# A product that waits for the candidates, candidates formed between searches, and a copy given to ScalarE

## The chip, the cores and the metric

One core of one Trainium2 chip runs the kernel. The metric is the device time of one execution in microseconds (us). The engines are TensorE (PE in the profile; its weight loads PEld), VectorE (DVE), ScalarE (ACT), GpSimd (POOL) and SyncE (SP).

## The reference, cut to what matters

A decoder layer over 32 sequences of 56 tokens with 128 channels: self-attention, cross-attention over 1500 context rows, and a feed-forward layer that picks experts by product keys. The change is in the last of these alone:

```python
q = (xn @ w_q.T).reshape(b, s, 2, NH, KD).transpose(2, 0, 1, 3, 4)
sim = jnp.einsum('pbnhd,hkpd->pbnhk', q, keys_p)          # two lists of 32 scores for each of 8 heads
scores, idx = jax.lax.top_k(sim, K)                        # best 8 of each list
all_scores = (scores[0][..., :, None] + scores[1][..., None, :]).reshape(b, s, NH, K * K)
all_idx = (idx[0][..., :, None] * NK + idx[1][..., None, :]).reshape(b, s, NH, K * K)
sc, pk = jax.lax.top_k(all_scores, K)                      # best 8 of the sums
indices = jnp.take_along_axis(all_idx, pk, axis=-1)
hmid = jnp.einsum('bnd,bnhkd->bnhk', inputs, down[indices])
hmid = jax.nn.sigmoid(sc) * jax.nn.gelu(hmid, approximate=False)
return jnp.einsum('bnhk,bnhkd->bnd', hmid, up[indices])    # added to the residual rows
```

## The kernel before, in words

The two attentions take the first 302 us. The feed-forward layer then works on 1792 tokens as 7 duos (numbered 0 to 6) of two tiles of 128 tokens, t = 0 and t = 1. Each engine has its own program with waits on semaphores; the order of the instructions on an engine is the order in its code.

VectorE, `duo(i)` (line 944): `best_keys(i + 1, 0)`, `parts(i)`, `mark(i + 1, 0)`, `picks(i)`, `best_keys(i + 1, 1)`, `mark(i + 1, 1)`. `best_keys` finds the 8 largest of each list (16 MAX8, line 879), their places in the first lists (`places(0)`, 8 searches, line 875), adds the candidates (4 TENSOR_TENSOR from `val` to `cand`, line 886; only the 20 sums that can be among the best 8), finds the places in the second lists (`places(1)`), the 8 best candidates (line 893) and their places (line 900). `mark` compares these with a counter and writes `hit` (line 907; the array lies in the storage of `xn`, which is its name in the profile). `parts` (lines 914 to 916) splits the expert's number and weight of duo i; `picks` (lines 922 to 934) builds the one-hot matrices `b_hi`, `b_lo` and `pick_u`. The six duos 0 to 5 run in a loop of 3 passes of two; duos 2 and 4 begin a new pass.

GpSimd, `duo(i)` (line 364): `mix(i - 1)` multiplies the weights spread for duo i - 1 with its activations (two products, line 355; `act_w` lies in `x2`, `x` in the profile); `experts(i + 1, t)` turns the places into numbers of experts (`idf` and `cexp`, lines 332, 333 and 336, six small instructions) and then multiplies `hit` with them (one product, line 343); `residual(i)` (line 348) copies the residual rows of a duo to `x2s`, between the two calls of `experts`.

ScalarE, `duo(i)` (line 608): `mix_copies(i - 1)`, `normed`, `expert_copies(i)`, `weights`, `rows(i - 1)`, `first_u(i)`, `gelus(i)`, `normed`, `weights`.

TensorE, `duo(i)` (line 1293): a transpose of the weights, the key scores of the next duo, `expert_transposes(i)` (line 1263, from the products of GpSimd), `gather(i - 1)` (lines 1287 and 1290, from `x2s` and from what `mix` wrote), key scores, `hidden(i)` (line 1244, waits for the activations of ScalarE in its second half), and `spread(i)` (lines 1274 and 1275, waits for `picks(i)` and `first_u(i)`).

Lines that the steps below touch: 343 and 355 (GpSimd's products), 348 (the copies), 875, 879, 886, 893, 900 and 907 (VectorE's searches, candidates and marks), 915, 916, 924 and 931 (parts and picks), 589, 594 and 606 (ScalarE's rows, activations and first one-hot columns).

Of the kernel before, what the change touches and what calls it, by code (L numbers as in the profile page):

```python
# [17 lines left out]
ALU = mybir.AluOpType  # L18
# [7 lines left out]
NH, NK, TOPK = 8, 32, 8  # L26
# [69 lines left out]
def decoder_block(nc, x, zeros, ctx, pack_a, pack_b, pack_q, out):  # L96
    ca, na = columns(PACK_A)
    cb, nb = columns(PACK_B)
    with ExitStack() as stack:
# [119 lines left out]
        def bank(n, a=0, b=BANK):  # L219
# [8 lines left out]
            "ln_var ln_std ln_done t_psum t_copied q2_psum q2_copied q2_ready "  # L228
            "cT_psum0 cT_psum1 cT_a cT_d s2_psum m2_ready p2_ready p2T_psum p2T_a p2T_d o2_psum o2_ready o2T_psum oT_ready y2_psum x2_done "
            "bn_var bn_std bn_ready h_psum h_done iota_done "  # L230
            "xbn_ready sim_psum sim_read best_ready weight_ready index_ready hit_ready expert_ready "
            "x2s_ready ew_psum ew_copied ew_read eu8_ready first_u picks mix_psum bank_spread mix_copied mixed out_psum res_ready").split()}
        block = stack.enter_context(nc.Block())

# [37 lines left out]
        def _(pool):  # L272
# [53 lines left out]
                    pool.sem_inc(s["apart_pool"], 1)  # L326
                    nc.gpsimd.tensor_copy(q2[j], q2T[:, bass.ds((2 * i + 2 + j) * 128, 128)]).then_inc(s["q2_ready"], 1)  # L327

            def experts(i, t):
                pool.wait_ge(s["index_ready"], 2 * i + (t + 1))  # L330
                pool.sem_inc(s["apart_pool"], 1)
                ch.did(nc.gpsimd.tensor_scalar(idf[:, t, 0], idx[:, t, 0], float(NK), 0.0, ALU.mult, ALU.add))
                ch.did(nc.gpsimd.tensor_copy(idf[:, t, 1], idx[:, t, 1]))
                ch.wait()
                for a0, na_, nb_, at in SPANS:
                    ch.did(nc.gpsimd.tensor_tensor(
                        cexp[:, at:at + na_ * nb_, t, :].rearrange("p (a b) h -> p a b h", b=nb_),
                        idf[:, t, 0, :, a0:a0 + na_].rearrange("p h (a o) -> p a o h", o=1).to_broadcast([128, na_, nb_, NH]),
                        idf[:, t, 1, :, 0:nb_].rearrange("p h (o b) -> p o b h", o=1).to_broadcast([128, na_, nb_, NH]), ALU.add))
                ch.wait()  # L340
                pool.wait_ge(s["hit_ready"], 2 * i + (t + 1))
                h4 = hit[:, :, t, :].rearrange("p c (h k) -> p c h k", h=NH)
                nc.gpsimd.tensor_tensor(h4, h4, cexp[:, :, t, :].rearrange("p c (h o) -> p c h o", o=1).to_broadcast([128, NCAND, NH, TOPK]),  # L343
                                        ALU.mult).then_inc(s["expert_ready"], 1)

            def residual(i):
                for t in range(2):
                    last = nc.gpsimd.tensor_copy(x2s[:, t, :], x2T[:, bass.ds(i * 2 * TILE + t * TILE, TILE)])
                last.then_inc(s["x2s_ready"], 1)
            def mix(i):  # L350
                pool.wait_ge(s["mix_copied"], i + 1)
                pool.wait_ge(s["h_done"], (V // 2) * (i + 1))
                pool.sem_inc(s["apart_pool"], 1)
                for t in range(2):
                    nc.gpsimd.tensor_tensor(act_w[:, t], act_w[:, t], gelu[:, :, bass.ds(i * 2 * TILE + t * TILE, TILE)], ALU.mult).then_inc(s["mixed"], 1)

            pool.wait_ge(s["t_copied"], 8)
            residual(0)
            experts(0, 0)
            experts(0, 1)  # L360
            experts(1, 0)
            experts(1, 1)

            def duo(i, ahead=True):
                mix(i - 1)
                if ahead:
                    experts(i + 1, 0)
                pool.wait_ge(s["out_psum"], i)
                pool.sem_inc(s["apart_pool"], 1)
                residual(i)  # L370
                if ahead:
                    experts(i + 1, 1)
            with pool.Fori(0, (DUOS - 3) // 2) as i:
                ch.enter(i, 24)
                for j in range(2):
# [37 lines left out]
        def _(act):  # L413
# [154 lines left out]
            def normed(i, t):  # L568
                act.wait_ge(s["sim_psum"], 2 * i + (t + 1))
                nc.scalar.activation(xbn[:, t, :], xlT[:, bass.ds(i * 2 * TILE + t * TILE, TILE)], ACT.Identity,  # L570
                                     scale=bsc[:, 2:3], bias=bsc[:, 3:4]).then_inc(s["xbn_ready"], 1)
# [14 lines left out]
            def rows(i):  # L586
                act.wait_ge(s["out_psum"], i + 1)
                act.wait_ge(s["out_done"], 16 * i + 16)
                nc.scalar.activation(res[:, :, :], bank(7, 0, 256).rearrange("p (t c) -> p t c", t=2), ACT.Copy).then_inc(s["res_ready"], 1)  # L589

            def gelus(i):
                for r in range(V // 2):
                    act.wait_ge(s["h_psum"], (V // 2) * i + (r + 1))
                    nc.scalar.activation(gelu[:, 2 * r:2 * r + 2, bass.ds(i * 2 * TILE, 2 * TILE)],  # L594
                                         bank(6 + r % 2).rearrange("p (v n) -> p v n", v=2), ACT.Gelu).then_inc(s["h_done"], 1)
# [7 lines left out]
            def first_u(i):  # L603

                act.wait_ge(s["eu8_ready"], i + 1)
                nc.scalar.activation(pick_u[:, :, 0:V], eu8[:, :, :], ACT.Relu, scale=-1.0, bias=1.0).then_inc(s["first_u"], 1)

            def duo(i):
                if after(i, 1):
                    mix_copies(i - 1)  # L610
                if before(i, 2):
                    normed(i + 2, 0)
                expert_copies(i)
                if before(i, 1):
                    weights(i + 1, 0)
                if after(i, 1):
                    rows(i - 1)
                first_u(i)
                gelus(i)
                if before(i, 2):  # L620
                    normed(i + 2, 1)
                if before(i, 1):
                    weights(i + 1, 1)
            for n in range(2):
                for t in range(2):
                    normed(n, t)
            for t in range(2):
                weights(0, t)
            duo(0)
# [8 lines left out]
        def _(dve):  # L638
# [146 lines left out]
            def residual(p, par):  # L785
                dve.wait_ge(s["y2_psum"], p + 1)
                nc.vector.tensor_tensor(x2[:, bass.ds(p, 1), :], bank(7, 256, 384).rearrange("p (o n) -> p o n", o=1),
                                        x1[:, bass.ds(p, 1), :], ALU.add).then_inc(s["x2_done"], 1)
                dve.wait_ge(s["x2_done"], p + 2)
                pair_stats(x2, p)  # L790
# [71 lines left out]
            def best_keys(i, t):  # L862

                dve.wait_ge(s["sim_psum"], 2 * i + (2 + t + 1))
                if after(i, 1):

                    dve.wait_ge(s["expert_ready"], 2 * i + (t - 1))
                    dve.wait_ge(s["weight_ready"], 2 * i + (t - 1))
                dve.sem_inc(s["apart"], 1)
                v_t, i_t = val[:, t], idx[:, t]  # L870
                sim = bank(4 + t).rearrange("p (a h k) -> p a h k", a=2, h=NH)

                def places(a):
                    for h in range(NH):
                        ch.did(nc.vector.max_index(i_t[:, a, h, :], v_t[:, a, h, :], sim[:, a, h, :]))  # L875

                for a in range(2):
                    for h in range(NH):
                        ch.did(nc.vector.max(v_t[:, a, h, :], sim[:, a, h, :]))
                ch.wait_apart(s["apart"], but=NH)  # L880
                places(0)
                ch.wait(but=NH)


                for a0, na_, nb_, at in SPANS:
                    ch.did(nc.vector.tensor_tensor(
                        cand[:, t, :, at:at + na_ * nb_].rearrange("p h (a b) -> p h a b", b=nb_),
                        v_t[:, 0, :, a0:a0 + na_].rearrange("p h (a o) -> p h a o", o=1).to_broadcast([128, NH, na_, nb_]),
                        v_t[:, 1, :, 0:nb_].rearrange("p h (o b) -> p h o b", o=1).to_broadcast([128, NH, na_, nb_]), ALU.add))
                places(1)  # L890
                ch.wait_apart(s["apart"], but=NH)
                for h in range(NH):
                    ch.did(nc.vector.max(best[:, t, h, :], cand[:, t, h, :]))
                ch.wait(but=NH)
                dve.sem_inc(s["sim_read"], 1)
                dve.sem_inc(s["index_ready"], 1)
                ch.wait_apart(s["apart"])
                dve.sem_inc(s["best_ready"], 1)  # L898
                for h in range(NH):
                    ch.did(nc.vector.max_index(pos[:, t, h, :], best[:, t, h, :], cand[:, t, h, :]))  # L900
# [48 lines left out]
                best_keys(i + 1, 1)  # L949
                mark(i + 1, 1)  # L950
            with dve.Fori(0, (DUOS - 1) // 2) as i:
                ch.enter(i, 2 * (2 * (16 + 16 + 4 + 8 + 8) + 3 + 2 + 4 + U // V - 1))
                for j in range(2):
                    duo(2 * i + j)
            ch.leave((DUOS - 1) // 2)
# [412 lines left out]
```

## Time and profile before

| | |
|---|---|
| runs shown | 541.75, 543.69, 544.99 us; median 543.69 |
| profiled execution, its own time | 543.2 us |
| its span, first to last instruction | 541.4 us |
| busy over the span | PE 442.6 us (82%), PEld 348.8 (64%), DVE 407.6 (75%), ACT 216.7 (40%), POOL 147.4 (27%) |
| busy from 302 us to 541 us | PE 164.7, PEld 136.0, DVE 205.1, ACT 68.3, POOL 100.2 |

The profiled execution is 0.5 us below the median of the runs shown. The shares over the whole span mix the attentions, where TensorE is nearly always busy, with the feed-forward layer, where VectorE is; the change is judged from the second row of busy times and from the order of single instructions in one duo. An instruction's duration in the trace includes the time that it stood started but held up, so one operation with two very different durations is itself a reading. POOL's spans are rough.

### The profile page before, as it was taken

The page shows a single profiled execution, that of the slowest core. Times are in us where ns is not written, and L with a number is a line of the kernel's source. Part 1 is how long each engine was busy: PE and PEld are TensorE (multiplying, and loading weights), DVE is VectorE, ACT ScalarE, POOL GpSimd, SP SyncE. Part 2 cuts the span into 40 slices and gives each one's busy share as a digit, 9 for nine tenths or more (in the row PEclk, how much of TensorE's full clock was granted, in tenths as well). Part 3 has the DMA queues.
Part 4 walks back from the last instruction along what each step waited for, and adds up shares of the span by engine and source line. Part 5 has one row for each costly group of instructions (what it writes and reads, how often), then busy time and mean ns, then how long its engine had stood idle before and what let it go on. Part 6 is the DMA issues. An engine that isn't in the chain of part 4 may idle for free. (4 is left out here: it accounts for less than half of the span.)

```text
span 541.4 us, 14245 instructions
## 1 busy us (share of the span) xinstructions
PE 442.6 (82%) x5223; PEld 348.8 (64%) x5223; DVE 407.6 (75%) x1693; ACT 216.7 (40%) x401; POOL 147.4 (27%) x206
## 2 busy tenths in 40 slices
PE   1889999978999999999998534967849587684867
PEld 1667777765688687787777222756638376573767
DVE  2899999967455465455466699999899979999571
ACT  1454554566445345345464304232242423224230
POOL 1343334430000000000000153461726537163600
PEclk9999999999999999999998858585765858668596
DMA  9991000010356646646100000000000000000000
GB/s 222 219 217 48 0 0 0 10 70 1 95 136 146 193 116 163 177 114 179 49 2 1 0 1 0 4 10 3 12 1 3 10 2 10 1 11 2 3 11 11
DMA packets 8730, 30.51 MB, mean 56 GB/s; under 512 B 696, under 2 KB 4280, under 8 KB 8408
## 3 DMA queue, kind: packets, MB, share of 16 engines
q1 hardware_dynamic: 8680, 29.89, 21.9%
q8 instruction: 25, 0.41, 0.3%
q14 instruction: 25, 0.20, 0.1%
HBM read 28.97 MB, written 0.92 MB: 55 GB/s over the span
## 5 line engine op out<-in xcount | busy, mean ns | idle before, releaser
L1274 PE MATMUL PS<-b_hi,AR 128*128 128x16 f16 x896 | 54.8, 192 | 25.0 <-DVEq L936 25.0
L1274 PEld LDWEIGHTS PS<-b_hi,AR 128*128 128x128 f16 x896 | 54.0, 108 | 29.0 <-DVEq L936 29.0
L1244 PE MATMUL PS<-xlT,KB 128*128 (+1 forms) x112 | 35.1, 467 | 26.9 <-ACT AR L594 22.1
L1275 PE MATMUL PS<-b_lo,AR 128*128 128x16 f16 x896 | 54.7, 192 | 0.0
L1275 PEld LDWEIGHTS PS<-b_lo,AR 128*128 128x128 f16 x896 | 54.1, 107 | 0.0
L1244 PEld LDWEIGHTS PS<-xlT,KB 128*128 128x128 f32 x112 | 24.5, 230 | 38.3 <-ACT AR L594 24.9
L1070 PE MATMUL PS<-KA,AR 125*128 125x125 f32 x384 | 46.8, 272 | 0.8 <-ACT AR L417 0.8
L343 POOL TENSOR_TENSOR xn<-xn,cexp 128x1280 f16<-128x1280 f16 x14 | 41.8, 2985 | 17.8 <-DVE xn L907 17.8
L1154 PE MATMUL PS<-AR 125*64 125x128 f32 x768 | 46.6, 279 | 0.0
L1136 PE MATMUL PS<-AR 128*64 128x500 f32 x192 | 43.8, 591 | 1.3 <-ACT XA L499 0.9
L1070 PEld LDWEIGHTS PS<-KA,AR 125*128 125x128 f32 x384 | 41.6, 141 | 4.7 <-issue 3.5
L782 DVE COPY AR<-PS 125x512 f32<-125x512 f32 x16 | 11.1, 691 | 44.2 <-PE PS L1144 44.2
L1154 PEld LDWEIGHTS PS<-AR 125*64 125x64 f32 x768 | 42.7, 140 | 2.0 <-issue 0.2
L672 DVE COPY AR<-PS 128x500 f32<-128x500 f32 x48 | 32.4, 677 | 10.5 <-PE PS L1070 10.5
L327 POOL COPY AR<-XA 128x128 f32 x14 | 4.1, 293 | 132.6 <-PE PS L1136 120.3
L507 ACT ACTIVATE AR<-PS 125x512 f32<-125x512 f32 x32 | 19.1, 597 | 49.4 <-PE PS L1144 49.4
L875 DVE FIND_INDEX8 idx<-val,PS 128x8 uint16<-128x32 f32 x224 | 37.6, 185 | 0.0
L934 DVE TENSOR_SCALAR AR<-eu 128x1024 f16<-128x1024 uint16 x105 | 35.8, 418 | 0.2
L1017 PE MATMUL PS<-AR 128*64 128x224 f32 x256 | 32.9, 379 | 2.6 <-DVE AR L717 2.2
L577 ACT ACTIVATE weight<-best 128x64 f32<-128x64 f32 x14 | 3.6, 256 | 75.7 <-DVEq L898 75.6
L1290 PE MATMUL PS<-KB,x 128*128 128x128 f32 x224 | 33.7, 315 | 0.0
L1290 PEld LDWEIGHTS PS<-KB,x 128*128 128x128 f32 x224 | 33.0, 233 | 0.3 <-DVE x L964 0.3
(146 smaller groups left out, 980.6 us busy)
## 6 DMA issues: line engine op xcount, KB each, us to landing
AR<-ctx SPq DMA_DIRECT2D x16, 1344.0 KB
AR<-ctx SPq DMA_DIRECT2D x16, 156.0 KB
KB<-pack_b SPq DMA_DIRECT2D x1, 1280.0 KB, 13.6
XA<-pack_q SPq DMA_DIRECT2D x1, 1024.0 KB, 4.7
KA<-pack_a SPq DMA_DIRECT2D x1, 965.0 KB, 6.8
XA<-x SPq DMA_DIRECT2D x4, 224.0 KB
out<-res SPq DMA_DIRECT2D x7, 128.0 KB, 1.8
XA<-zeros SPq DMA_DIRECT2D x2, 64.0 KB
```

Of the source, the lines that this page charges most:

```text
L343: nc.gpsimd.tensor_tensor(h4, h4, cexp[:, :, t, :].rearrange("p c (h o) -> p c h o", o=1).to_broadcast([128, NCAND, NH, TOPK]), ALU.mult). ...
L672: nc.vector.tensor_copy(ctxT[par][:, 0, g, :], bank(banks[g][0], 0, TG * ROWS)).then_inc(s["cT_d"], 1)
L875: ch.did(nc.vector.max_index(i_t[:, a, h, :], v_t[:, a, h, :], sim[:, a, h, :]))
L934: ch.did(nc.vector.tensor_single_scalar(pick_u[:, :, a * V:(a + 1) * V], eu8[:, :, :], a * V, op=ALU.is_equal))
L1017: last = mm(o, qx[par][:, g, b * TP:(b + 1) * TP], kx[par][:, :, b * TP:b * TP + T], **one)
L1070: last = nc.tensor.transpose(bank(banks[g][b], k * ROWS, (k + 1) * ROWS), ring[slot][0:ROWS, b, g * TG + k, :], ident[0:ROWS, 0:ROWS])
L1136: last = mm(PS[b * TP:(b + 1) * TP, g, 0:TG * ROWS], q2[par][:, b * TP:(b + 1) * TP], ctxT[par][:, b, g, :], **one)
L1154: last = mm(bank(7, 0, 128)[b * TP:(b + 1) * TP, :], prob2T[0:ROWS, t, b * TP:(b + 1) * TP], ring[slot][0:ROWS, b, t, :], start=t == 0, st ...
L1244: last = mm(bank(6 + r % 2, k * 256, k * 256 + 256), wb("down")[:, v * U:(v + 1) * U], xlT[:, bass.ds(i * 2 * TILE, 2 * TILE)], **one)
L1274: mm(o, pick_u[:, n, :], b_hi[:, :, n], start=True, stop=False)
L1275: last = mm(o, pick_u[:, n, :], b_lo[:, :, n], start=False, stop=True)
L1290: last = mm(o, act_w[:, t, v, :], wb("up")[:, v * C:(v + 1) * C], start=False, stop=v == V - 1)
```

## The change

GpSimd's `experts` is split into `numbers` (the six small instructions) and `experts` (the product). The product for t = 0 gets a wait for the candidates of t = 1 of the same duo, and `mix`, but in the last duo, a wait for the candidates of t = 0 of the next. VectorE forms the candidates after the first two of its 16 searches instead of after eight, and raises `cand_ready` with the last of the four additions. The copies of the residual rows go from GpSimd to ScalarE, after `rows` and ahead of `first_u`.

```diff
-            def experts(i, t):
+            def numbers(i, t):
                 pool.wait_ge(s["index_ready"], 2 * i + (t + 1))
...
+            def experts(i, t):
+                if t == 0:
+                    pool.wait_ge(s["cand_ready"], 2 * i + 2)
                 ch.wait()
                 pool.wait_ge(s["hit_ready"], 2 * i + (t + 1))
...
-            def residual(i):
-                for t in range(2):
-                    last = nc.gpsimd.tensor_copy(x2s[:, t, :], x2T[:, bass.ds(i * 2 * TILE + t * TILE, TILE)])
-                last.then_inc(s["x2s_ready"], 1)
-            def mix(i):
+            def mix(i, gated):
                 pool.wait_ge(s["mix_copied"], i + 1)
                 pool.wait_ge(s["h_done"], (V // 2) * (i + 1))
+                if gated:
+                    pool.wait_ge(s["cand_ready"], 2 * i + 5)
...
+            def round_ahead(i):
+                for t in range(2):
+                    numbers(i, t)
+                    experts(i, t)
...
             def duo(i, ahead=True):
-                mix(i - 1)
+                mix(i - 1, ahead)
                 if ahead:
-                    experts(i + 1, 0)
-                pool.wait_ge(s["out_psum"], i)
-                pool.sem_inc(s["apart_pool"], 1)
-                residual(i)
-                if ahead:
-                    experts(i + 1, 1)
+                    round_ahead(i + 1)
...
+            def residual(i):
+                for t in range(2):
+                    last = nc.scalar.activation(x2s[:, t, :], x2T[:, bass.ds(i * 2 * TILE + t * TILE, TILE)], ACT.Copy)
+                last.then_inc(s["x2s_ready"], 1)
...
                 if after(i, 1):
                     rows(i - 1)
+                    residual(i)
                 first_u(i)
...
-                places(0)
-                ch.wait(but=NH)
+                places(0, 0, 2)
+                ch.wait(but=2)
...
+                    if at + na_ * nb_ < NCAND:
+                        ch.did(last)
+                last.then_inc(s["cand_ready"], 1)
+                places(0, 2, NH)
+                places(1, 0, NH)
+                ch.wait(but=2 * NH - 2)
+                dve.wait_ge(s["cand_ready"], 2 * i + (t + 1))
+                dve.sem_inc(s["apart"], 1)
```

## Rows read from the trace of the kernel before

**Rows 1.** Waits, 340 to 541 us: engine, line, releaser: total us, times, longest
```profile
PE PS L1274 <- DVEq L936: 21.8, 6, 5.0
```
**Rows 2.** Timeline of DVE, duo 3: start us, duration us, instruction, count [idle before]
```profile
403.06 1.66 DVE L879 MAX8 val<-PS 128x8 f32<-128x32 f32 x16 [0.44 <-DVE AR L934]
...
410.03 0.82 DVE L907 TENSOR_TENSOR xn<-pos,iota_c 128x1280 f16<-128x1280 uint16 x1
410.77 1.66 DVE L879 MAX8 val<-PS 128x8 f32<-128x32 f32 x16
413.67 4.59 DVE L886 TENSOR_TENSOR cand<-val 128x64 f32<-128x64 f32 x4
...
421.68 0.27 DVE L914 SCALAR_TENSOR_TENSOR w_lo<-PS,w_hi 128x128 f16<-128x128 f32 x1
421.87 0.18 DVE L915 TENSOR_SCALAR ev<-eT 128x128 uint16<-128x128 uint16 x1
...
423.41 1.21 DVE L924 TENSOR_TENSOR eu<-eu,iota_u 128x1024 uint16<-128x1024 uint16 x1
424.78 2.63 DVE L931 TENSOR_TENSOR b_hi<-pick_v,w_hi 64x1024 f16<-64x1024 f16 x1 [0.15 <-DVE eu L924]
...
435.02 1.66 DVE L879 MAX8 val<-PS 128x8 f32<-128x32 f32 x16 [0.44 <-DVE AR L934]
```
**Rows 3.** Timeline of POOL, the same duo
```profile
411.00 2.40 POOL L343 TENSOR_TENSOR xn<-xn,cexp 128x1280 f16<-128x1280 f16 x1 [1.13 <-DVE xn L907]
413.35 4.66 POOL L355 TENSOR_TENSOR x<-x,AR 128x1024 f32<-128x1024 f32 x2
419.94 0.24 POOL L332 TENSOR_SCALAR idf<-idx 128x64 f32<-128x64 uint16 x1 [1.93 <-DVEq L896]
...
423.04 3.83 POOL L343 TENSOR_TENSOR xn<-xn,cexp 128x1280 f16<-128x1280 f16 x1 [1.41 <-DVE xn L907]
426.81 1.45 POOL L348 COPY x2s<-x2T 128x128 f32 x2
```
**Rows 4.** Timeline of DVE, duo 2, which begins a loop pass
```profile
381.37 1.66 DVE L879 MAX8 val<-PS 128x8 f32<-128x32 f32 x16 [2.61 <-POOL xn L343]
384.28 2.03 DVE L886 TENSOR_TENSOR cand<-val 128x64 f32<-128x64 f32 x4
```
**Rows 5.** Timeline of POOL and DVE, duo 0, in which GpSimd has no mix
```profile
319.17 2.38 POOL L343 TENSOR_TENSOR xn<-xn,cexp 128x1280 f16<-128x1280 f16 x1 [1.15 <-DVE xn L907]
...
321.85 0.51 DVE L886 TENSOR_TENSOR cand<-val 128x64 f32<-128x64 f32 x4
```
**Rows 6.** Timeline of DVE, duo 6, parts and picks with no product of t = 0
```profile
512.48 1.57 DVE L915 TENSOR_SCALAR ev<-eT 128x128 uint16<-128x128 uint16 x1
...
516.27 0.69 DVE L931 TENSOR_TENSOR b_hi<-pick_v,w_hi 64x1024 f16<-64x1024 f16 x1 [0.15 <-DVE eu L924]
```
**Rows 7.** Timeline of DVE, duo 0, the picks with a product but no copies
```profile
328.87 2.63 DVE L931 TENSOR_TENSOR b_hi<-pick_v,w_hi 64x1024 f16<-64x1024 f16 x1 [0.15 <-DVE eu L924]
...
333.46 5.12 DVE L934 TENSOR_SCALAR AR<-eu 128x1024 f16<-128x1024 uint16 x15
```
**Rows 8.** Timeline of ACT: two normed copies before duo 0, then duo 3
```profile
301.74 0.88 ACT L570 ACTIVATE xbn<-xlT,bsc 128x128 f32<-128x128 f32 x2 [0.29 <-PEq L1231]
...
410.63 2.06 ACT L582 ACTIVATE x<-PS 128x512 f32<-128x512 f32 x4 [1.73 <-PE PS L1275]
...
424.71 1.06 ACT L606 ACTIVATE AR<-eu 128x1024 f16<-128x1024 uint16 x1 [3.64 <-DVEq L927]
```
**Rows 9.** Timeline of PE, duo 3: the end of gather and of hidden
```profile
418.61 1.95 PE L1290 MATMUL PS<-KB,x 128*128 128x128 f32 x16
...
429.60 1.63 PE L1244 MATMUL PS<-xlT,KB 128*128 x4
```
**Rows 10.** The tile cand: operation, count: duration ns min/median/max, first and last start
```profile
L893 DVE MAX8 best<-cand x112: 153/158/166, 308.2 to 504.3; 128x8 f32<-128x20 f32 x112
L900 DVE FIND_INDEX8 pos<-best,cand x112: 169/173/178, 309.3 to 505.8; 128x8 uint16<-128x20 f32 x112
```

More of the change, by code:

```diff
@@ L230, in decoder_block @@
             "bn_var bn_std bn_ready h_psum h_done iota_done "
-            "xbn_ready sim_psum sim_read best_ready weight_ready index_ready hit_ready expert_ready "
+            "xbn_ready sim_psum sim_read best_ready weight_ready index_ready hit_ready cand_ready expert_ready "
             "x2s_ready ew_psum ew_copied ew_read eu8_ready first_u picks mix_psum bank_spread mix_copied mixed out_psum res_ready").split()}
@@ L355, in mix @@
                     nc.gpsimd.tensor_tensor(act_w[:, t], act_w[:, t], gelu[:, :, bass.ds(i * 2 * TILE + t * TILE, TILE)], ALU.mult).then_inc(s["mixed"], 1)
[L357 to L362, printed above, removed]
+            def round_ahead(i):
+                for t in range(2):
+                    numbers(i, t)
+                    experts(i, t)
+            round_ahead(0)
+            round_ahead(1)
             def duo(i, ahead=True):
-                mix(i - 1)
+                mix(i - 1, ahead)
                 if ahead:
-                    experts(i + 1, 0)
-                pool.wait_ge(s["out_psum"], i)
-                pool.sem_inc(s["apart_pool"], 1)
-                residual(i)
-                if ahead:
-                    experts(i + 1, 1)
+                    round_ahead(i + 1)
             with pool.Fori(0, (DUOS - 3) // 2) as i:
@@ L626, in _ @@
                     normed(n, t)
+            residual(0)
             for t in range(2):
@@ L871, in best_keys, with places @@
                 sim = bank(4 + t).rearrange("p (a h k) -> p a h k", a=2, h=NH)
-                def places(a):
-                    for h in range(NH):
+                def places(a, h0, h1):
+                    for h in range(h0, h1):
                         ch.did(nc.vector.max_index(i_t[:, a, h, :], v_t[:, a, h, :], sim[:, a, h, :]))
@@ L880, in best_keys @@
                 ch.wait_apart(s["apart"], but=NH)
-                places(0)
-                ch.wait(but=NH)
+                places(0, 0, 2)
+                ch.wait(but=2)
                 for a0, na_, nb_, at in SPANS:
-                    ch.did(nc.vector.tensor_tensor(
+                    last = nc.vector.tensor_tensor(
                         cand[:, t, :, at:at + na_ * nb_].rearrange("p h (a b) -> p h a b", b=nb_),
                         v_t[:, 0, :, a0:a0 + na_].rearrange("p h (a o) -> p h a o", o=1).to_broadcast([128, NH, na_, nb_]),
-                        v_t[:, 1, :, 0:nb_].rearrange("p h (o b) -> p h o b", o=1).to_broadcast([128, NH, na_, nb_]), ALU.add))
-                places(1)
-                ch.wait_apart(s["apart"], but=NH)
+                        v_t[:, 1, :, 0:nb_].rearrange("p h (o b) -> p h o b", o=1).to_broadcast([128, NH, na_, nb_]), ALU.add)
+                    if at + na_ * nb_ < NCAND:
[6 more added lines that the diff above has]
+                dve.sem_inc(s["apart"], 1)
                 for h in range(NH):
@@ L951, in _ @@
             with dve.Fori(0, (DUOS - 1) // 2) as i:
-                ch.enter(i, 2 * (2 * (16 + 16 + 4 + 8 + 8) + 3 + 2 + 4 + U // V - 1))
+                ch.enter(i, 2 * (2 * (16 + 16 + 3 + 8 + 8) + 3 + 2 + 4 + U // V - 1))
                 for j in range(2):
```

## The prediction

> **What bounds the kernel now.** I read the waits first, then the timeline of VectorE and of GpSimd over one duo. In the waits TensorE's `spread` stands 21.8 us, six times, for VectorE's picks [rows 1]. VectorE's timeline closes the case: the same MAX8 group comes back after 32.0 us (403.06 to 435.02), with 0.44 us of idle time before it [rows 2]. So VectorE sets the duo's length; but two of its instructions are far too long. The four additions of the candidates take 0.51 us in duo 0 [rows 5] and 4.59 in duo 3 [rows 2]; GpSimd's `mix` runs from 413.35 to 418.01 [rows 3], and the additions end at 418.26, right behind it. The first `b_hi` takes 0.69 us in duo 6 [rows 6] and 2.63 in duo 3 [rows 2], while GpSimd's product of t = 0 runs until 426.87 [rows 3]. These are instructions held up, not working: an operation with two inputs in SBUF and a GpSimd product don't run side by side here. MAX8 does: at 410.77 it takes 1.66 us under a product of GpSimd, and 1.66 at 403.06 without one [rows 2, 3].
>
> **The change, part by part.** *The product of t = 0 leaves the picks.* It now waits for the candidates of t = 1, which come after the picks, so `b_hi` costs 0.69 instead of 2.63: 1.94 us, in duos 0 to 5 (six such rows), 11.6 us. Its new place lies under VectorE's searches. They read one operand from SBUF at most, and the two that read `cand` in SBUF keep to 153 to 166 and 169 to 178 ns over all 112 instructions, GpSimd's numbers running beside some of them [rows 10], so I take nothing for them. *mix leaves the candidates.* Eight searches lie between the end of the maxima (412.43) and the additions (413.67), 0.155 us each [rows 2]; the additions come six searches, 0.93 us, earlier, and these six follow them. In duo 3 they would start at 412.74 and now meet the product of t = 1, which runs until 413.40 [rows 3]. I let them wait until 413.45, 0.71 us, and end at 413.96. Of the 4.59 - 0.51 = 4.08 us, 3.37 stay, in duos 1, 3 and 5: 10.1 us. Duos 2 and 4 start a loop pass after 2.61 us of idle time, which I take for the loop's own, since no semaphore that this MAX8 waits for is set by that product (the agreement in time with its end would then be chance); there the additions lose only 2.03 - 0.51 = 1.52 us to `mix` [rows 4], and the product is over: 3.0 us together. Duo 0 had no mix to lose to; its additions, moved to 320.92, meet the product until 321.55 [rows 5]: 0.68 us lost with the 0.05.
>
> *What the moved work meets next.* Semaphore to GpSimd's start takes 0.15 us (mark ends 410.85, product starts 411.00) [rows 2, 3]. With C for the end of the additions, `mix` ends at C + 0.15 + 4.66 = C + 4.81. VectorE gets from C to `w_lo` in 421.68 - 418.26 = 3.42 plus the six searches, 4.35, and to `ev` at C + 4.54. `ev` is held by a running mix, 1.57 us in duo 6 [rows 6]: it would wait 0.27 us. Queued behind `mix` on GpSimd are the numbers of t = 0, six instructions over 1.69 us (from 419.94 to 421.63, the next product's start less its 1.41 of idle time) [rows 3], which used to lie under the searches and now fall on parts, mark and picks. No row shows them there. The nearest are the two copies at 426.81, 1.45 us among `b_hi` and `b_lo` [rows 3]: from the first `b_hi` to the start of the comparisons of line 934 duo 0, which has no copies there, takes 4.59 us (328.87 to 333.46) [rows 7], duo 3 4.68 (424.78 to 429.46, which is 435.02 less 0.44 and the 5.12 of the comparisons) [rows 2, 7]. That is 0.05 an instruction, so I take 0.3 us; the ends are 0 and 1.69, each of the six holding VectorE for its whole length. On the second tile the product of t = 0 runs until about 0.2 us after the indices are there and pushes the numbers of t = 1 against the mark: 0.1 us, from 0 to 0.3. Together 0.67 us in duos 1 to 5 and 0.1 in duo 0: 3.5 us.
>
> The row on which side yields: the product of t = 0 starts at 423.04, before the subtraction for `eu8` at 423.41, yet that runs its full speed (1.21) and the product is the one that is stretched, 3.83 against 2.40 us [rows 2, 3]. So a train of VectorE operations without a gap keeps GpSimd out, and I give the numbers the small price. The Trainium skill (SBUF — State Buffer, Who interferes with whom) says that the pair of ports is held for a whole instruction by whoever issues first, and the other blocks fully. By that, the numbers could hold up each operation that comes after one of them; this result is a rival below, 530 us where the row gives 523. The blocking itself the trace bears out (4.59 against 0.51); the order of issue at 423.41 it does not.
>
> *The copies on ScalarE.* They leave GpSimd, where nothing waited for them in the loop. On ScalarE two activations of this shape from SBUF take 0.88 us [rows 8]. They stand ahead of `first_u`, so they are the edit that needs cover. The ring through the other engines, from the end of one picks to the end of the next `hidden`: spread and mix copies from 402.62 (403.06 less 0.44) to 412.69, 10.07 us [rows 2, 8]; mix 4.81; the gather's rest after mix 2.55 (418.01 to 420.56) [rows 3, 9]; rows 0.5 (they end at 421.07, where ScalarE's idle 3.64 us ahead of `first_u` begin); copies 0.9; from `first_u` to the end of `hidden` 6.5 (424.71 to 431.23) [rows 8, 9]. That is 25.3 us against the new period of VectorE, 32.0 - 3.37 - 1.94 + 0.67 = 27.4, or 29.2 where a pass begins. From C, `hidden` ends at C + 15.3, and the picks at C + 4.35 + 12.90 - 1.94 + 0.57 = C + 15.9 (12.90 is 421.68 to 434.58 [rows 2]). The cover is 0.6 us; what exceeds it shifts `spread`, and another 1.2 us are absorbed because the mix copies end 1.2 us before C. So the copies cost nothing; without the cover, 0.9 us a duo.
>
> Where duo 6 ends the kernel nothing changes: its `mix` has no new wait, and from the last mark on all steps keep their distances.
>
> **The sum.** 11.6 + 10.1 + 3.0 - 0.7 - 3.5 = 20.5 us. The profiled execution has 543.2 us, so 522.7; it lies 0.5 us below the median of the runs shown, so 523.2.
>
> **The rivals.** *Numbers that block.* If each of the six small instructions holds VectorE for its length, five duos lose 1.4 us more each, 7 us: 530. For it speaks that `mix` does just that to `ev`; against it the copies, and the stretched product at 423.04. *The ring comes late.* If gather, copies and activations take over 1.8 us more than above, `mix` starts after C and its end falls later on parts: about 1 us a duo, 528. For it speak the cover of 0.6 us and the new place of the copies; against it 3.35 us of slack today (hidden ends at 431.23, picks at 434.58 [rows 2, 9]). *The mark stays free and so do the numbers:* then 519.7; and if the product of t = 1 also gave way to the additions, 2.8 us less, 517. *Slower than before:* one mechanism, the same ring. From 32.0 us on, 6.7 more than its 25.3, VectorE would have to wait for spread and mix in every duo; at 33 us a period five duos give 549. Only the gate of `mix` and the copies lengthen it, by 1.3 and 0.9 us, so this is unlikely. *It doesn't do what it says:* if VectorE met the product just as long in its new place, in the searches, the gain on `b_hi` would be lost and some 535 remain; the rows of the searches speak against it.
>
> **How the numbers follow.** The forecast gets 0.60, with its free variant 0.10, blocking numbers 0.15, the late ring 0.09, the searches held up 0.02, slower 0.02, and 0.02 for no visible change. 0.5% (2.7 us) is about what a measurement of this kernel can tell from no change; all cases but the last two lie beyond it: faster 0.96, same 0.02, slower 0.02. The range reaches from the free variant with the runs' own scatter of 1.5 us (516) to blocking numbers with the same (532).
>
> **What would show it.** After the change: a DVE period near 27.4 and 29.2 us in turn; the first `b_hi` at 0.69 in all duos; the additions at 0.51, or 1.2 where they meet the product of t = 1; `ev` somewhat long (0.4); the product of t = 0 at 2.4 us under the searches of t = 1; `first_u` waiting for nothing but the copies; `spread` still waiting for the picks, for well under 1 us. Parts and picks longer by over 1 us, with POOL's small instructions among them, would be the first rival; `spread` released by `hidden` or ScalarE, the second.

## Result, and the profile after

| | before | after |
|---|---|---|
| median of the runs | 543.61 us (541.75 to 544.99, 4 runs) | 520.30 us (519.53 to 522.26, 4 runs) |
| profiled execution, its own time | 543.2 us | 520.97 us |
| its span | 541.4 us | 519.2 us |

The ratio is 0.958, with a 95% interval of 0.954 to 0.962: 23 us less, where 20.5 were forecast, and inside the range.

VectorE's timeline of duo 3 after the change, the same columns as [rows 2]:

```profile
393.51 1.67 DVE L884 MAX8 val<-PS 128x8 f32<-128x32 f32 x16 [0.44 <-DVE AR L945]
395.43 0.51 DVE L891 TENSOR_TENSOR cand<-val 128x64 f32<-128x64 f32 x4
...
400.47 0.82 DVE L918 TENSOR_TENSOR xn<-pos,iota_c 128x1280 f16<-128x1280 uint16 x1
401.21 1.66 DVE L884 MAX8 val<-PS 128x8 f32<-128x32 f32 x16
403.12 1.11 DVE L891 TENSOR_TENSOR cand<-val 128x64 f32<-128x64 f32 x4
...
408.65 0.27 DVE L925 SCALAR_TENSOR_TENSOR w_lo<-PS,w_hi 128x128 f16<-128x128 f32 x1
408.84 0.36 DVE L926 TENSOR_SCALAR ev<-eT 128x128 uint16<-128x128 uint16 x1
...
409.22 0.85 DVE L918 TENSOR_TENSOR xn<-pos,iota_c 128x1280 f16<-128x1280 uint16 x1
...
410.64 1.43 DVE L935 TENSOR_TENSOR eu<-eu,iota_u 128x1024 uint16<-128x1024 uint16 x1
412.23 0.81 DVE L942 TENSOR_TENSOR b_hi<-pick_v,w_hi 64x1024 f16<-64x1024 f16 x1 [0.15 <-DVE eu L935]
...
420.66 1.66 DVE L884 MAX8 val<-PS 128x8 f32<-128x32 f32 x16 [0.44 <-DVE AR L945]
```

The period is 27.15 us (393.51 to 420.66) instead of 32.0. The two long instructions are gone: the additions of t = 0 take 1.11 us instead of 4.59, `b_hi` 0.81 instead of 2.63 [rows 2]. GpSimd in the same duo, the answer to [rows 3]:

```profile
401.45 2.39 POOL L347 TENSOR_TENSOR xn<-xn,cexp 128x1280 f16<-128x1280 f16 x1 [1.12 <-DVE xn L918]
404.49 4.66 POOL L357 TENSOR_TENSOR x<-x,AR 128x1024 f32<-128x1024 f32 x2 [0.65 <-DVE cand L891]
409.12 0.28 POOL L332 TENSOR_SCALAR idf<-idx 128x64 f32<-128x64 uint16 x1
409.35 0.82 POOL L333 CAST idf<-idx 128x64 f32<-128x64 uint16 x1
410.26 2.94 POOL L336 TENSOR_TENSOR cexp<-idf 128x64 f32<-128x64 f32 x4
423.31 2.39 POOL L347 TENSOR_TENSOR xn<-xn,cexp 128x1280 f16<-128x1280 f16 x1 [10.11 <-DVE cand L891]
```

`mix` starts after the additions (404.23) and the product of t = 0 waits 10.11 us for its place under the searches, where it takes 2.39 us instead of 3.83. The six small instructions in between now lie on parts and picks, and it is they that are stretched: 409.12 to 413.20, 4.1 us instead of 1.69.

### The profile page after: what moved, and what is told of

Same layout as the page of the kernel before. It is cut to its first block, busy times and chain, and to the rows that moved or that the text cites. A ratio compares the mean times of both kernels' runs of the same rounds, so it can differ in the third digit from the quotient of the medians.

```text
span 519.2 us, 14256 instructions
## 1 busy us (share of the span) xinstructions
PE 442.1 (85%) x5223; PEld 349.1 (67%) x5223; DVE 386.6 (74%) x1693; ACT 219.1 (42%) x415; POOL 141.5 (27%) x192
## 4 chain that ended last, share of the span: by engine, by line
PE 43%; DVE 43%; issue 7%; ACT 3%; DMA 1%; POOL 1%; DVEq 1%; SPq 0%; PEldq 0%; POOLq 0%; ACTq 0%
PE PS L1147 8%; PE PS L1165 8%; PE PS L1081 7%; DVE idx L880 7%; DVE AR L945 6%; PE PS L1155 5%; DVE val L884 4%; DVE pos L911 3%; DVE neg L720 2%; PE PS L1028 2%; PE PS L1301 2%; PE PS L994 2%; DVE best L904 2%; DVE b_hi L942 2%; DVE cand L891 2%
## 5 line engine op out<-in xcount | busy, mean ns | idle before, releaser
L347 POOL TENSOR_TENSOR xn<-xn,cexp 128x1280 f16<-128x1280 f16 x14 | 33.5, 2392 | 77.1 <-DVE cand L891 68.8
L1165 PEld LDWEIGHTS PS<-AR 125*64 125x64 f32 x768 | 42.2, 138 | 2.0 <-issue 0.2
L1301 PE MATMUL PS<-KB,x 128*128 128x128 f32 x224 | 37.1, 335 | 4.8 <-POOL x L357 4.8
L1255 PE MATMUL PS<-xlT,KB 128*128 (+1 forms) x112 | 31.3, 428 | 11.1 <-ACT AR L597 10.7
L677 DVE COPY AR<-PS 128x500 f32<-128x500 f32 x48 | 32.5, 678 | 10.5 <-PE PS L1081 10.5
L1301 PEld LDWEIGHTS PS<-KB,x 128*128 128x128 f32 x224 | 35.4, 249 | 6.6 <-POOL x L357 6.3
L1255 PEld LDWEIGHTS PS<-xlT,KB 128*128 128x128 f32 x112 | 22.8, 211 | 20.6 <-ACT AR L597 13.7
L1028 PE MATMUL PS<-AR 128*64 128x224 f32 x256 | 31.3, 365 | 3.3 <-DVE AR L722 2.5
L511 ACT ACTIVATE AR<-PS,nb 128x1500 f32<-128x1500 f32 x16 | 24.2, 1512 | 21.3 <-DVE nb L780 21.3
```

The lines of the kernel that those rows point to most:

```text
L677: nc.vector.tensor_copy(ctxT[par][:, 0, g, :], bank(banks[g][0], 0, TG * ROWS)).then_inc(s["cT_d"], 1)
L1028: last = mm(o, qx[par][:, g, b * TP:(b + 1) * TP], kx[par][:, :, b * TP:b * TP + T], **one)
L1165: last = mm(bank(7, 0, 128)[b * TP:(b + 1) * TP, :], prob2T[0:ROWS, t, b * TP:(b + 1) * TP], ring[slot][0:ROWS, b, t, :], start=t == 0, st ...
L1255: last = mm(bank(6 + r % 2, k * 256, k * 256 + 256), wb("down")[:, v * U:(v + 1) * U], xlT[:, bass.ds(i * 2 * TILE, 2 * TILE)], **one)
L1301: last = mm(o, act_w[:, t, v, :], wb("up")[:, v * C:(v + 1) * C], start=False, stop=v == V - 1)
```

## Experiments

Two theories of the gain were set against each other. A: it is made of collisions between VectorE's operations with two inputs in SBUF and GpSimd's instructions, and each gate pays its own share. B: it comes from GpSimd's queue, which no longer waits for the gather and has no copies to make. The absolute times of single executions scatter with the attentions ahead of this layer (the layer's first MAX8 starts anywhere from 300.9 to 305.0 us in these traces), so beside the medians this table has the part that is compared best, from that MAX8 to the end of the span, in one execution of each. Each ratio is to executions of the kernel before made beside that kernel, whose medians were 543.61 us for the change, 542.10 for the four runs below it and 543.09 for the last three:

| kernel | median, us | ratio to before (95%) | first MAX8 to end, profiled, us |
|---|---|---|---|
| before | 543.61 | | 541.4 - 303.55 = 237.85 |
| the change | 520.30 | 0.958 (0.954 to 0.962) | 519.2 - 302.88 = 216.32 |
| product gate alone | 532.08 | 0.982 (0.980 to 0.984) | 529.3 - 301.98 = 227.32 |
| mix gate alone | 537.54 | 0.990 (0.986 to 0.994) | 535.7 - 303.27 = 232.43 |
| copies alone | 542.31 | 1.000 (0.998 to 1.001) | 538.2 - 300.88 = 237.32 |
| late candidates | 524.41 | 0.966 (0.963 to 0.969) | 524.3 - 305.04 = 219.26 |
| numbers after the picks | 517.56 | 0.954 (0.951 to 0.957) | 515.8 - 302.78 = 213.02 |
| VectorE's loop written out | 517.45 | 0.953 (0.950 to 0.956) | 516.7 - 303.61 = 213.09 |
| both of these | 515.45 | 0.948 (0.945 to 0.951) | 513.6 - 304.51 = 209.09 |

**The product gate alone**, on the kernel before (its `cand_ready` is raised as in the change, but the additions stay after eight searches):

```diff
             def experts(i, t):
...
+                if t == 0:
+                    pool.wait_ge(s["cand_ready"], 2 * i + 2)
                 ch.wait()
                 pool.wait_ge(s["hit_ready"], 2 * i + (t + 1))
```

> The kernel before with one part of the change: GpSimd's product of t = 0 waits for the candidates of t = 1; the candidates stay after eight searches, mix has no gate, the copies stay on GpSimd. Theory A (the gain is made of collisions between VectorE's operations with two inputs in SBUF and GpSimd's products, each gate paying its own share): the first b_hi falls from 2.63 to about 0.7 us in six duos, the candidates stay at 4.6 and 2.0 us; the numbers of t = 0 stay under the searches, the copies now come between product and the numbers of t = 1 and push these onto the mark, about 0.4 us a duo; some 533 us (531 to 536). Theory B (the gain comes from GpSimd's queue, which no longer waits for the gather and copies): about 543 us, no change.

532.08 us, near the 533 of A; B is out for this part. `b_hi` takes 0.68 us, as A has it, but other things came out otherwise than expected. The additions did not stay as they were: in duos 2 to 5 they hold VectorE 0.7 to 0.9 us longer than in the kernel before. In duo 3 they start under the product of t = 1, which stands in GpSimd's queue behind the product of t = 0, the copies and the numbers, and then wait for `mix` as well. The mark, which was to lose 0.4 us a duo, lost 0.2 in duo 5 and nothing else. Of duo 3:

```profile
404.16 5.48 DVE L888 TENSOR_TENSOR cand<-val 128x64 f32<-128x64 f32 x4
```
```profile
402.48 2.39 POOL L345 TENSOR_TENSOR xn<-xn,cexp 128x1280 f16<-128x1280 f16 x1
404.83 4.66 POOL L357 TENSOR_TENSOR x<-x,AR 128x1024 f32<-128x1024 f32 x2
```

Duo 1, with no copies in GpSimd's queue ahead of it, made up for this by luck. The first row is VectorE's, the second GpSimd's, both of duo 1; the third is VectorE's in the same duo of the kernel before:

```profile
346.10 0.52 DVE L888 TENSOR_TENSOR cand<-val 128x64 f32<-128x64 f32 x4
```
```profile
346.14 5.01 POOL L357 TENSOR_TENSOR x<-x,AR 128x1024 f32<-128x1024 f32 x2
```
```profile
349.63 4.58 DVE L886 TENSOR_TENSOR cand<-val 128x64 f32<-128x64 f32 x4
```

Here the additions start 0.04 us ahead of `mix`: they run at full speed and `mix` is stretched from 4.66 to 5.01. In the kernel before they start 0.3 us behind it and take 4.58. Between these two the order of the starts differs, but to start first isn't enough: in duo 3 above the additions start 0.67 us ahead of `mix` and wait for it all the same. From the maxima of t = 0 to those of t = 1 duo 1 takes 4.8 us less than before, duos 3 and 5 only 1.2 less. So 3.6 of this run's gain are duo 1's luck; without it I estimate some 536 us.

**The mix gate alone**, again on the kernel before with the additions in their old place:

```diff
-            def mix(i):
+            def mix(i, gated):
                 pool.wait_ge(s["mix_copied"], i + 1)
                 pool.wait_ge(s["h_done"], (V // 2) * (i + 1))
+                if gated:
+                    pool.wait_ge(s["cand_ready"], 2 * i + 5)
```

> The kernel before with the other gate alone: mix waits for the candidates of t = 0 of the next duo, which stay after eight searches; the product of t = 0 and the copies stay as they were. Theory A: the candidates take 0.51 us in every duo, 4.08 us less in three duos and 1.52 in two, but mix now runs over parts: ev waits about 1.2 us for its end in all five, and the numbers of t = 0 fall on mark and picks (about 0.5 us); the product of t = 0 still meets b_hi or the comparisons behind it for about 2 us. Gain 12.2 + 3.0 - 8.5, some 537 us (534 to 540). Theory B: about 543 us.

537.54 us, where 537 was expected. VectorE's timeline of this run, duo 3:

```profile
412.03 0.53 DVE L888 TENSOR_TENSOR cand<-val 128x64 f32<-128x64 f32 x4
...
416.18 1.35 DVE L922 TENSOR_SCALAR ev<-eT 128x128 uint16<-128x128 uint16 x1
...
420.77 0.81 DVE L938 TENSOR_TENSOR b_hi<-pick_v,w_hi 64x1024 f16<-64x1024 f16 x1 [0.15 <-DVE eu L931]
421.50 2.87 DVE L938 TENSOR_TENSOR b_lo<-pick_v,w_lo 64x1024 f16<-64x1024 f16 x1
```

The additions are free, and the cost has wandered: `ev` waits 1.2 us for the end of `mix`, and the product of t = 0, pushed back by the stretched numbers, here holds `b_lo` for 2.2 us where it held `b_hi` for 1.94. A gate that only moves a collision to the next two-input operation keeps little of its gain.

**The copies alone**, on the kernel before: GpSimd's `residual` and its wait for `out_psum` are left out, and ScalarE has it after `rows(i - 1)` as in the change.

```diff
                 if after(i, 1):
                     rows(i - 1)
+                    residual(i)
                 first_u(i)
```

> The kernel before with the copies of the residual rows on ScalarE, ahead of its first one-hot columns, and nothing else. Theory A: the picks lose the 0.1 us that the copies cost among b_hi and b_lo; ScalarE's 0.5 us is covered by over 3 us between the end of hidden and the end of the picks; 543 us, within 1 us of before. Theory B: GpSimd is free of its wait for the gather, and most of the gain of 23 us is here: under 535 us.

The ratio is 0.9999: no change, so the copies and the wait for the gather are not the cause by themselves, and B is out as it stood. Beside the product gate alone they may count: there they take 0.53 us of the queue ahead of the product of t = 1 and `mix`. The three parts alone take 10.5 + 5.4 + 0.5 = 16.4 us off the layer (last column of the table), the change 21.5. The next run finds 2.9 of the missing 5.1; the other 2.2 I put down to the parts needing each other (with the mix gate alone the product still holds `b_lo`, with the product gate alone the additions wait longer), which no further run shows. The sum of the three is itself of little use, since 3.6 of the 10.5 are the luck of duo 1.

**Candidates in their old place**, in the changed kernel:

```diff
-                places(0, 0, 2)
-                ch.wait(but=2)
+                places(0, 0, NH)
+                ch.wait(but=NH)
...
-                places(0, 2, NH)
...
-                ch.wait(but=2 * NH - 2)
+                ch.wait(but=NH)
```

> The changed kernel with the candidates after eight searches again, as before, both gates kept. Theory A: the additions no longer meet the product of t = 1 (0.51 instead of 1.1 us in the duos without a pass start), but mix starts 0.4 to 0.9 us later and VectorE is 0.6 us earlier at ev, so ev waits 1.3 us for the end of mix instead of 0.2; the product of t = 0 starts 0.9 us later and pushes the numbers of t = 1 against the mark, 0.1 to 0.5 us. About 1.2 us a duo in five duos: some 526 us (523 to 529). Rival (only the gates count, the place of the candidates doesn't): 520 us.

524.41 us, 1.6 less than expected and within the range; the layer is 2.9 us longer than after the change (219.26 against 216.32). The early additions are worth this although they meet the product of t = 1 in four duos (0, 1, 3 and 5): in this run `ev` takes 1.36 us in duo 3, 0.36 in the change.

```profile
406.95 0.52 DVE L891 TENSOR_TENSOR cand<-val 128x64 f32<-128x64 f32 x4
...
411.09 1.36 DVE L925 TENSOR_SCALAR ev<-eT 128x128 uint16<-128x128 uint16 x1
```

**The numbers of t = 0 after the picks**, in the changed kernel:

```diff
             def numbers(i, t):
+                if t == 0 and (not isinstance(i, int) or i >= 1):
+                    pool.wait_ge(s["picks"], i)
                 pool.wait_ge(s["index_ready"], 2 * i + (t + 1))
```

> The changed kernel, but GpSimd's numbers of t = 0 wait for the end of VectorE's picks, so that they run beside the maxima and not beside parts, mark and picks. Theory A (what is left of the collisions after the change is 0.5 to 0.6 us a duo from the six small instructions): from w_lo to the next maxima 11.5 us instead of 12.0 to 12.1, the period 26.6 us, the product of t = 0 not later since the numbers end before the candidates of t = 1; some 2.7 us less than the changed kernel, 517.6 us. If the six instructions cost nothing, 520.3 us; if they delay the product of t = 0, more than that.

517.56 us. VectorE and GpSimd in duo 3 of this run:

```profile
407.46 0.27 DVE L927 SCALAR_TENSOR_TENSOR w_lo<-PS,w_hi 128x128 f16<-128x128 f32 x1
407.65 0.36 DVE L928 TENSOR_SCALAR ev<-eT 128x128 uint16<-128x128 uint16 x1
...
418.93 1.66 DVE L886 MAX8 val<-PS 128x8 f32<-128x32 f32 x16 [0.44 <-DVE AR L947]
```
```profile
418.84 0.25 POOL L334 TENSOR_SCALAR idf<-idx 128x64 f32<-128x64 uint16 x1 [10.88 <-DVEq L949]
...
421.58 2.39 POOL L349 TENSOR_TENSOR xn<-xn,cexp 128x1280 f16<-128x1280 f16 x1 [1.04 <-DVE cand L893]
```

From `w_lo` to the next maxima VectorE needs 11.47 us (407.46 to 418.93) instead of 12.01, and the product of t = 0 still waits for the candidates alone. So the six small instructions cost 0.54 us a duo in the change; what is left above duo 0's 11.31 is `ev`, held by `mix` for 0.2.

**VectorE's loop written out**, in the changed kernel:

```diff
-            with dve.Fori(0, (DUOS - 1) // 2) as i:
-                ch.enter(i, 2 * (2 * (16 + 16 + 3 + 8 + 8) + 3 + 2 + 4 + U // V - 1))
-                for j in range(2):
-                    duo(2 * i + j)
-            ch.leave((DUOS - 1) // 2)
+            for d in range(DUOS - 1):
+                duo(d)
```

> The changed kernel with VectorE's loop of three passes written out, nothing else. Theory L (the 2.5 to 2.6 us of idle time ahead of duos 2 and 4 are the loop's own step back): the idle time goes; the additions of those duos then meet the product of t = 1 as in the others (0.6 us), so every period is 27.2 us, 2.0 to 2.2 us less in two duos, some 516 us. Rival P (VectorE waits there for GpSimd's product, with whose end the idle time ends in the trace of before): the idle time stays, 520 us.

517.45 us, 1.4 more than L expected, but the idle time is gone and P with it. The first maxima of duo 2 and its additions, in the change and then in this run:

```profile
374.56 1.67 DVE L884 MAX8 val<-PS 128x8 f32<-128x32 f32 x16 [2.63 <-POOL xn L347]
376.47 0.51 DVE L891 TENSOR_TENSOR cand<-val 128x64 f32<-128x64 f32 x4
```
```profile
372.52 1.66 DVE L884 MAX8 val<-PS 128x8 f32<-128x32 f32 x16
374.43 1.09 DVE L891 TENSOR_TENSOR cand<-val 128x64 f32<-128x64 f32 x4
```

Five periods take 135.76 us (337.64 to 473.40) instead of 140.03 (336.99 to 477.02), 4.27 less, as expected. From there to the end this execution took 43.3 us, the change's 42.2. 0.8 of these 1.1 us lie in TensorE's last gather (7.06 us, 506.82 to 513.88, against 6.27, 510.11 to 516.38), at a mean granted clock of 0.64 here and 0.75 there; why it was less, no run tells. By windows of the last 6 us, after the change and then in this run (window, busy us and instructions of PE, PEld, DVE, ACT, POOL, granted clock, DMA share, GB/s):

```profile
511.00:517.00 6.00, 5.38 (x34) 5.18 (x34) 0.13 (x1) 0.38 (x1) 0.00 (x0) 0.75 0.00 0
```
```profile
508.00:514.00 6.00, 5.88 (x34) 5.68 (x33) 0.00 (x0) 0.09 (x1) 0.00 (x0) 0.64 0.00 0
```

**Both of the last two edits** in one kernel.

> Both of the last two: VectorE's loop written out and the numbers of t = 0 after the picks. If both hold and add up: periods of 26.6 us throughout, some 513.5 us. If TensorE and ScalarE set the period once VectorE's falls below 27 us: the waits of spread for the picks go to zero and the time stays near 515 us.

515.45 us (513.65 to 515.64), the fastest kernel here: ratio 0.948 to before. That is 2 us more than the 513.5 expected, and by the time alone it would fit the other case, near 515. The layer decides: its periods are 26.5 us throughout (26.6 expected), and its gains add up and more, 3.3 + 3.2 and 7.2 together; 1.6 us of the difference are the later start of its first MAX8 in the profiled execution (304.51 against 302.88). `spread` waits as long for the picks as after the change, 2.1 us a time:

```profile
PE PS L1284 <- DVEq L949: 12.8, 6, 2.7
```

VectorE still sets the period.

**What kind of GpSimd instruction holds the additions**: two runs of the kernel before in which `mix` is another instruction on the same area.

```diff
-                    nc.gpsimd.tensor_tensor(act_w[:, t], act_w[:, t], gelu[...], ALU.mult).then_inc(s["mixed"], 1)
+                    nc.gpsimd.memset(act_w[:, t], 0.5).then_inc(s["mixed"], 1)
...
+                    nc.gpsimd.tensor_copy(act_w[:, t], gelu[...]).then_inc(s["mixed"], 1)
```

> The kernel before with GpSimd's two products of mix replaced by two fills of the same area: it leaves out the multiplication with the activations, GpSimd writes and doesn't read. By the smaller fills of this kernel (205 ns for 128 columns, 342 for 288) one takes about 1 us, so that the additions of the candidates, which start 0.3 us after the first fill, lie beside them for some 1.6 us. Theory R (the additions are held by a GpSimd instruction that reads SBUF, for their second input): the additions take 0.51 us in duos 1, 3 and 5. Rival W (any GpSimd instruction on SBUF holds them): about 2 us.

> The kernel before with the two products of mix replaced by two copies of the activations: it leaves out the spread weights, GpSimd reads one operand and writes one. By the copy of 128 columns (293 ns) one takes 1 to 2 us. Theory R and rival W alike: the additions in duos 1, 3 and 5 are held until shortly behind the second copy, 2 to 4 us; only if a second operand of GpSimd is needed for the collision, 0.51 us.

GpSimd and VectorE in duo 3, first with the fills, then with the copies:

```profile
409.07 1.84 POOL L355 MEMSET x<- 128x1024 f32 x2
```
```profile
409.41 0.52 DVE L886 TENSOR_TENSOR cand<-val 128x64 f32<-128x64 f32 x4
```
```profile
409.33 2.02 POOL L355 COPY x<-AR 128x1024 f32 x2
```
```profile
409.65 1.94 DVE L886 TENSOR_TENSOR cand<-val 128x64 f32<-128x64 f32 x4
```

Both kernels leave work out and ran once (528.42 and 531.88 us), so only these rows are read. Both times the additions start 0.3 us into GpSimd's work. Beside the fills they take 0.52 us, beside the copies 1.94 (a little less than the 2 to 4 expected) and end at 411.59, 0.24 behind them; duos 1 and 5 show the same, 0.52 to 0.53 and 1.94 to 1.95. GpSimd's reading is what holds these additions; being busy and writing are not. The Trainium skill (SBUF — State Buffer, Who interferes with whom) says just this of instructions with two SBUF inputs against GpSimd instructions that read SBUF, and these two runs agree. What holds `ev`, which has one input in SBUF, these two runs don't show: in neither does it meet the fills or the copies.

## Why the prediction was right, step by step

*VectorE sets the period:* right. The forecast was 27.4 and 29.2 us in turn; the six starts of the maxima behind the picks give 27.15, 29.37, 27.15, 29.19 and 27.17.

*`b_hi`, 1.94 us in six duos:* right in mechanism and size. It takes 0.68 us in duo 0 and 0.8 in the others, where the numbers now lie (their price is counted below). In duo 0, without `mix` and with the numbers in their old place, `w_lo` to the next maxima falls from 13.25 us (325.77 to 339.02) to 11.31 (325.68 to 336.99), 1.94. The product's new place costs the searches nothing, as taken: between the start of the maxima of t = 1 and the end of the mark lie 7.78 us, before 7.79 [rows 2], and the product takes 2.39.

*The candidates, 3.37 us in three duos, 1.52 in two, 0.68 lost in duo 0:* right. In duo 3 the additions end 3.02 us after the start of the maxima instead of 7.49 (410.77 to 418.26 [rows 2]), 4.47 earlier, less the six searches behind them, and the path from there to `w_lo` grew from 3.42 to 4.42: 3.47 kept. The 0.6 us that they lose to the product of t = 1 was forecast as 0.7.

*What the moved work meets, 0.67 us:* right. Duo 3 needs 12.01 us from `w_lo` to the maxima, 0.70 above duo 0 (duos 2 and 4 0.8); the run with the numbers behind the picks splits it into 0.54 for the numbers and some 0.2 for `ev`, forecast as 0.3 and 0.27. The mark of t = 1 lost nothing (forecast 0.1). The price of the numbers was the disputed one: by the rule of the Trainium skill (SBUF — State Buffer, Who interferes with whom) that whoever issues first holds the ports it could have been 1.7. Duo 1 of the product gate's run, with 0.04 us between the starts, agrees with that rule. It didn't tell how a train of VectorE's operations fares: here the GpSimd instructions are the ones that stretch, to 4.1 us. The row that the prediction took for this, the product at 423.04 ahead of the subtraction at 423.41 [rows 2, 3], was read in part: another VectorE operation with two inputs was running when the product started,

```profile
422.81 0.68 DVE L922 TENSOR_TENSOR pick_v<-ev,iota_v 128x1024 f16<-128x1024 uint16 x1
```

so by the same rule the product has to wait for that first, and only the subtraction behind it went ahead out of turn. Why it did, no run tells. The small price of the numbers came true, but on a row that shows less than was read from it, so in part by luck.

*The copies on ScalarE cost nothing:* right, but the cover was sized wrongly. I gave it 0.6 us and forecast a wait of `spread` for the picks of well under 1 us; it is 2.2 us a time:

```profile
PE PS L1285 <- DVEq L947: 13.4, 6, 3.0
```

ScalarE in duo 3 shows where the difference lies:

```profile
411.66 0.39 ACT L587 ACTIVATE res<-PS 128x256 f32<-128x256 f32 x1 [4.02 <-PE PS L1301]
411.94 0.50 ACT L591 ACTIVATE x2s<-x2T 128x128 f32 x2
412.34 1.05 ACT L609 ACTIVATE AR<-eu 128x1024 f16<-128x1024 uint16 x1
...
417.47 0.60 ACT L597 ACTIVATE AR<-PS 128x512 f32 x1 [0.27 <-PE PS L1255]
```

The rows start 7.43 us after the additions' end, forecast 7.36. But the copies take 0.40 us of the queue instead of 0.9 (the row that I took held two with scale and bias), and from `first_u` to the last activation it is 5.1 us instead of 6.6 (424.71 to 431.35 in the trace of before), since ScalarE waits there 0.82 + 0.27 us for TensorE's `hidden` instead of 1.76 + 0.83. As forecast, `first_u` follows the copies without a wait.

*The loop's idle time:* taken as the loop's own, and the run without the loop shows it.

*The sum:* 20.5 us forecast. In the profiled executions the layer lost 21.5 us; a further 0.7 is the earlier start of its first MAX8 (302.88 against 303.55), which nothing in the change explains and which lies within the scatter of that start. The layer's 1.0 us above the forecast is made of small items of both signs. The terms unrounded give 20.66. From maxima to maxima, duos 1, 3 and 5 gained 4.8 us each where 4.64 follow from the terms, duo 0 1.36 for 1.16, duos 2 and 4 2.71 and 2.90 for 2.79; behind the last maxima lie 0.16 less. In duo 3 the mark (0.1) and the candidates (0.1) lost less, parts and picks 0.13 more, and the picks gained 0.1 that the forecast left out, since the copies are gone from GpSimd (from `w_lo` to the next maxima 13.34 us before, 13.25 with the copies alone moved).

## What to carry to other kernels

When an instruction shows two very different durations in one trace, look at what GpSimd does beside the long one, and move the GpSimd instruction that reads SBUF under VectorE work that the trace shows undisturbed beside it (here maxima and searches). One input in SBUF is no sure sign of that: `ev` has one and took 1.35 us beside `mix` instead of 0.18. A wait on a semaphore that VectorE raises at the right place is enough. Gate every GpSimd instruction that can slide into the gap, since one gate alone moves the collision to the next two-input operation. Where VectorE bounds, a written-out loop is worth the step back of each pass (here 2.9 us of the median for two steps).

## What the runs showed of the hardware that was not expected

In one duo a start 0.04 us ahead of `mix` instead of 0.3 behind it went with a wait of 0.35 us on GpSimd's side instead of 4.1 on VectorE's, so a small shift elsewhere can flip a duo by 4 us; a start 0.67 us ahead, under another product, did not help. And the numbers, six instructions of 1.69 us, cost VectorE only 0.54 us when they fall among its two-input operations, while they themselves take 4.1. In duo 3 the cast among them, 0.24 us when alone, takes 0.82 (409.35 to 410.17) and ends just behind the mark that runs beside it (409.22 to 410.07): it seems to get in between two VectorE operations, not beside one.
